# Ternary weights written as 16-bit integers and clipped in one pass, in a six-layer perceiver kernel on eight cores

### What is the reference?

```python
def _act_quant(x):                       # C (F alike, with 1e-5 as the floor)
    scale = 127.0 / jnp.clip(jnp.max(jnp.abs(x), axis=-1, keepdims=True), 0.0001, None)
    y = jnp.clip(jnp.round(x * scale), -128, 127) / scale

def _ternary_quant(w):                   # C: three matrices of 256 x 1024
    s = jnp.mean(jnp.abs(w))
    wq = jnp.round(jnp.tanh(w / (s + EPS))) * jnp.arctanh(s)

def weight_quant(w):                     # F: 24 matrices of 256 x 512
    scale = 1.0 / jnp.maximum(jnp.mean(jnp.abs(w)), EPS)
    return jnp.clip(jnp.round(w * scale), -1.0, 1.0) / scale

# D: softmax over 257 masked scores per head
```

### What was edited?

- The limits of a group become one size (C: 2 atanh(0.5) times the mean, F: the mean) and its reciprocal, one more dependent step on VectorE.
- `integers`: w times the reciprocal is written as 16-bit integers, one operation of one source (one for a group of C, two for one of F). `ternary`: one operation of one source clips both halves to -1..1 and writes bf16. Both on VectorE; GpSimd rounds nothing more.
- A slot of the ring is free after the integer write.
- In A the roundings stand in steps 2, 3, 4 and 6, not 3, 4, 5 and 7. Groups 13 and 14 move from E into steps 6 and 7 of D.
- The activations of C and F are rounded by an integer write in place of adding and subtracting a large constant.
- In D the custom operation takes the negated scores and their minimum, which is the bias itself; the negation goes, and the exponentials take scale -1.

```diff
-    A_MEANS, A_LOADS, A_ROUNDS = ..., {3: 3, 4: 4, 5: 5, 7: 6}, {3: 0, 4: 1, 5: 2, 7: 3}
-    A_LOWS = {2: 0, 3: 1, 4: 2, 6: 3}
+    A_MEANS, A_LOADS, A_ROUNDS = ..., {3: 3, 4: 4, 5: 5, 7: 6}, {2: 0, 3: 1, 4: 2, 6: 3}
-    ... D_ROUNDS = ..., {0: 8, 1: 9, 2: 10, 4: 11, 5: 12}
+    ... D_ROUNDS = ..., {0: 8, 1: 9, 2: 10, 4: 11, 5: 12, 6: 13, 7: 14}
...
         if g >= SLOTS:
-            eng.wait_ge(g_wt_ready.sem, g_wt_ready.at(g - SLOTS, 1))
+            eng.wait_ge(g_int_ready.sem, g_int_ready.at(g - SLOTS, 1))
...
+            size, inverse = f_ws[:, 0, m:m + 2], f_ws[:, 1, m:m + 2]
+            ins = dve.tensor_scalar(size, mean, n, EPS_W, ALU.mult, ALU.max)
+        ins.then_inc(g_size_ready.sem, 1)
+        dve.wait_ge(g_size_ready.sem, g_size_ready.at(g, 1))
+        dve.reciprocal(inverse, size).then_inc(g_limits.sem, 1)
...
-                ins = dve.tensor_scalar(g_neg[:, k, :], w[:, k, :], f_ws[:, 2, m:m + 1], None, ALU.is_lt)
...
-        ins = dve.scalar_tensor_tensor(to, w, limit, g_neg[:, k, :], ALU.is_gt, ALU.subtract)
+            ins = dve.tensor_scalar(g_int[:, k, :], w[:, k, :], f_ws[:, 1, m:m + 1], None, ALU.mult)
+        elif k == 0:
+            ins = dve.tensor_scalar(g_int[:, :, :], w, c_ws[:, 6, g:g + 1], None, ALU.mult)
...
+        dve.tensor_scalar(to, g_int[:, :, :], -1.0, 1.0, ALU.max, ALU.min).then_inc(g_wt_ready.sem, 1)
...
-                if b in A_LOWS:
-                    low_group(eng, A_LOWS[b])
...
-                tlink.link(dve, dve.tensor_scalar(flat, flat, hm[:, 6:7], MAGIC, ALU.mult, ALU.add))
+                tlink.link(dve, dve.tensor_scalar(hq[:, :], flat, hm[:, 6:7], None, ALU.mult))
-                dve.tensor_scalar(nh[:, :], flat, MAGIC, 127.0, ALU.subtract, ALU.min).then_inc(nh_ready.sem, 1)
+                dve.tensor_scalar(nh[:, :], hq[:, :], 127.0, None, ALU.min).then_inc(nh_ready.sem, 1)
...
-                    act.wait_ge(max_ready.sem, max_ready.at(b, u + 1))
+                    act.wait_ge(masked.sem, masked.at(b, 2 * u + 2))
-                                             accum_out=sm[j][:, g:g + 1])
+                                             scale=-1.0, accum_out=sm[j][:, g:g + 1])
...
-                                             scale=SCALE, scalar=NEG, op0=ALU.add, op1=ALU.max,
-                                             accum_out=mx[u][:, k:k + 1]).then_inc(masked.sem, 1)
-                dve.wait_ge(masked.sem, masked.at(b, 2 * u + 2))
-                dve.tensor_tensor(nm[u][:, :], zero[:, :], mx[u][:, :], ALU.subtract).then_inc(max_ready.sem, 1)
+                                             scale=-SCALE, scalar=-NEG, op0=ALU.add, op1=ALU.min,
+                                             accum_out=nm[u][:, k:k + 1]).then_inc(masked.sem, 1)
...
-            round_group(dve, D_MEANS[B - 2])
             step(0, prev=False, more2=False)
             step(NT - 1, more=False, more2=False)
-            low_group(dve, D_MEANS[B - 1])
-            round_half(dve, D_MEANS[B - 1], 0)
             scaled(NT - 1)
-            round_half(dve, D_MEANS[B - 1], 1)
             added(NT - 1)
```

More of the change, by code:

```diff
@@ L18 @@
 I32 = mybir.dt.int32
+I16 = mybir.dt.int16
 ALU = mybir.AluOpType
@@ L177, in put @@
         def put(self, name, shape, dt=F32):
-            at, width = self.top, 2 if dt == BF16 else 4
+            at, width = self.top, 2 if dt in (BF16, I16) else 4
             self.top = at + (int(np.prod(shape[1:])) * width + 31) // 32 * 32
@@ L218, in build @@
     SLOTS = 3
-    A_MEANS, A_LOADS, A_ROUNDS = {0: 0, 1: 1, 2: 2, 4: 3, 5: 4, 6: 5}, {3: 3, 4: 4, 5: 5, 7: 6}, {3: 0, 4: 1, 5: 2, 7: 3}
-    A_LOWS = {2: 0, 3: 1, 4: 2, 6: 3}
+    A_MEANS, A_LOADS, A_ROUNDS = {0: 0, 1: 1, 2: 2, 4: 3, 5: 4, 6: 5}, {3: 3, 4: 4, 5: 5, 7: 6}, {2: 0, 3: 1, 4: 2, 6: 3}
     B_MEANS, C_MEAN = (6, 7), 8
-    D_MEANS, D_LOADS, D_ROUNDS = {0: 9, 1: 10, 4: 11, 5: 12, 6: 13, 7: 14}, {1: 11, 2: 12, 3: 13, 4: 14}, {0: 8, 1: 9, 2: 10, 4: 11, 5: 12}
+    D_MEANS, D_LOADS, D_ROUNDS = {0: 9, 1: 10, 4: 11, 5: 12, 6: 13, 7: 14}, {1: 11, 2: 12, 3: 13, 4: 14}, {0: 8, 1: 9, 2: 10, 4: 11, 5: 12, 6: 13, 7: 14}
     f_shelf = Shelf(F_AT)
     f_wt = f_shelf.put("f_wt", [P, NW, WE], BF16)
-    f_ws = f_shelf.put("f_ws", [P, 3, NW])
+    f_ws = f_shelf.put("f_ws", [P, 2, NW])
     g_ring = f_shelf.put("g_ring", [P, SLOTS, 2, WE])
-    g_neg = f_shelf.put("g_neg", [P, 2, WE], BF16)
+    g_int = f_shelf.put("g_int", [P, 2, WE], I16)
     g_abs = f_shelf.put("g_abs", [P, 2, WE], BF16)
@@ L233, in build @@
     g_abs_sum, g_mean_psum, g_limits = signal("g_abs_sum", 2), signal("g_mean_psum"), signal("g_limits")
-    g_neg_done, g_wt_ready = signal("g_neg_done"), signal("g_wt_ready")
+    g_size_ready, g_int_ready, g_wt_ready = signal("g_size_ready"), signal("g_int_ready"), signal("g_wt_ready")
     def load_group(eng, g):
@@ L268, in limit_group @@
         if g < C_GROUPS:
[L269 to L272, removed]
+            n = 1.0 / (HID * FF)
+            dve.tensor_scalar(c_ws[:, 0, g:g + 1], mean[:, 0:1], n, None, ALU.mult)
@@ L273, in limit_group @@
+            size, inverse = c_ws[:, 1, g:g + 1], c_ws[:, 6, g:g + 1]
+            ins = dve.tensor_scalar(size, mean[:, 0:1], 1e-8 / n, 2.0 * ATANH_HALF * n, ALU.add, ALU.mult)
         else:
             n, m = 1.0 / (HID * IE), 2 * (g - C_GROUPS)
-            dve.tensor_scalar(f_ws[:, 0, m:m + 2], mean, n, EPS_W, ALU.mult, ALU.max)
-            dve.tensor_scalar(f_ws[:, 1, m:m + 2], mean, 0.5 * n, 0.5 * EPS_W, ALU.mult, ALU.max)
-            ins = dve.tensor_scalar(f_ws[:, 2, m:m + 2], mean, -0.5 * n, -0.5 * EPS_W, ALU.mult, ALU.min)
@@ L278, in limit_group @@
-        ins.then_inc(g_limits.sem, 1)
-    def low_group(dve, g):
-        w = g_ring[:, g % SLOTS, :, :]
[L283 to L290, removed]
-                ins = dve.tensor_scalar(g_neg[:, k, :], w[:, k, :], f_ws[:, 2, m:m + 1], None, ALU.is_lt)
-        ins.then_inc(g_neg_done.sem, 1)
@@ L294, in round_half @@
[L294 to L299, removed]
-            m = 2 * (g - C_GROUPS) + k
-            to, limit = f_wt[:, m, :], f_ws[:, 1, m:m + 1]
-        if k == 0:
-            dve.wait_ge(g_neg_done.sem, g_neg_done.at(g, 1))
-        ins = dve.scalar_tensor_tensor(to, w, limit, g_neg[:, k, :], ALU.is_gt, ALU.subtract)
-        if k == 1:
-            ins.then_inc(g_wt_ready.sem, 1)
+            size, inverse = f_ws[:, 0, m:m + 2], f_ws[:, 1, m:m + 2]
@@ new lines, in limit_group, with integers @@
+            ins = dve.tensor_scalar(size, mean, n, EPS_W, ALU.mult, ALU.max)
+        ins.then_inc(g_size_ready.sem, 1)
+        dve.wait_ge(g_size_ready.sem, g_size_ready.at(g, 1))
+        dve.reciprocal(inverse, size).then_inc(g_limits.sem, 1)
+    def integers(dve, g, k):
+        if k == 0:
+            dve.wait_ge(g_limits.sem, g_limits.at(g, 1))
+            if g > 0:
+                dve.wait_ge(g_wt_ready.sem, g_wt_ready.at(g, 0))
+        w = g_ring[:, g % SLOTS, :, :]
+        if g >= C_GROUPS:
+            m = 2 * (g - C_GROUPS) + k
+            ins = dve.tensor_scalar(g_int[:, k, :], w[:, k, :], f_ws[:, 1, m:m + 1], None, ALU.mult)
+        elif k == 0:
+            ins = dve.tensor_scalar(g_int[:, :, :], w, c_ws[:, 6, g:g + 1], None, ALU.mult)
+        if k == (1 if g >= C_GROUPS else 0):
+            ins.then_inc(g_int_ready.sem, 1)
@@ L308, in round_group, with ternary @@
+    def ternary(dve, g):
+        m = 2 * (g - C_GROUPS)
+        to = c_wt[:, g, :].rearrange("p (k e) -> p k e", k=2) if g < C_GROUPS else f_wt[:, m:m + 2, :]
+        dve.wait_ge(g_int_ready.sem, g_int_ready.at(g, 1))
+        dve.tensor_scalar(to, g_int[:, :, :], -1.0, 1.0, ALU.max, ALU.min).then_inc(g_wt_ready.sem, 1)
     def round_group(dve, g):
-        low_group(dve, g)
         for k in range(2):
-            round_half(dve, g, k)
+            integers(dve, g, k)
+        ternary(dve, g)
@@ L314, in round_pieces @@
     def round_pieces(dve, g):
-        return (lambda: low_group(dve, g), lambda: round_half(dve, g, 0), lambda: round_half(dve, g, 1))
+        return (lambda: integers(dve, g, 0), lambda: integers(dve, g, 1), lambda: ternary(dve, g))
     def keep_clock(pe, to, lhsT, rhs, products):
@@ L713, in step @@
                 if b in A_ROUNDS:
-                    round_half(dve, A_ROUNDS[b], 0)
+                    for k in range(2):
+                        integers(dve, A_ROUNDS[b], k)
                 if scores:
@@ L717, in step @@
                 if b in A_ROUNDS:
-                    round_half(dve, A_ROUNDS[b], 1)
+                    ternary(dve, A_ROUNDS[b])
             for b in range(3):
@@ L1207, in ternary_ffn @@
         cs = [sb(f"c_cs{j}", [P, 2]) for j in range(2)]
+        xq = sb("c_xq", [P, 2, HID], I16)
         nx = sb("c_nx", [P, 2, HID], BF16)
@@ L1216, in ternary_ffn @@
         out_scale = sb("c_out_scale", [P, NT])
+        hq = sb("c_hq", [P, FF], I16)
         nh = sb("c_nh", [P, FF], BF16)
@@ L1373, in quantised @@
                 for k in range(2):
```

(18 more changed lines are left out.)

### What did one profiled run look like?

The page is one execution under the profiler, slowest core; times in us unless marked ns, Lnnn a source line. Parts: engine busy times, 40 slices in busy tenths (PEclk is TensorE's granted clock), DMA queues, the critical chain, the costliest instruction groups (busy, mean ns, idle before and its releaser), DMA issues.

```text
span 391.2 us, 6219 instructions; the slowest of 8 cores (384.4 to 391.2 us)
## 1 busy us (share of the span) xinstructions
PE 291.9 (75%) x2045; PEld 208.5 (53%) x2045; DVE 277.1 (71%) x707; ACT 213.5 (55%) x531; POOL 113.9 (29%) x142
## 2 busy tenths in 40 slices
PE   1888999888966766975676687879768786748644
PEld 0776776656643543834374466557556663224333
DVE  1346688989793768779466999596307997596983
ACT  2118776577841144375133555796853761478971
POOL 1101281872621010121242444321104850441200
PEclk9989999999996686599566879699898979888986
DMA  7995111443020799330220044440000000000000
GB/s 156 278 222 193 32 29 30 138 139 112 6 74 35 230 284 276 109 110 0 100 55 16 13 134 134 137 135 2 0 2 0 13 16 4 1 0 2 1 13 13
DMA packets 21282, 31.73 MB, mean 81 GB/s; under 512 B 13506, under 2 KB 14980, under 8 KB 19204
## 3 DMA queue, kind: packets, MB, share of 16 engines
q1 hardware_dynamic: 19524, 18.77, 18.3%
q10 hardware_dynamic: 1728, 12.58, 9.8%
HBM read 30.52 MB, written 0.26 MB: 79 GB/s over the span
## 4 chain that ended last, share of the span: by engine, by line
DVE 35%; PE 33%; issue 11%; ACT 11%; DMA 6%; POOL 2%; ACTq 1%; SPq 0%; DVEq 0%; POOLq 0%
DMA g_ring<-in_g_w 4%; DVE f_wt L304 3%; PE ps L769 3%; PE ps L788 3%; DVE d_qs L1832 2%; PE ps L838 2%; DVE a_nm L644 2%; PE ps L819 2%; DMA a_wqk<-in_a_wqk 2%; PE ps L804 2%; PE ps L874 2%; PE ps L2006 2%; PE ps L2863 2%; ACT g_abs L251 2%; DVE d_st L1866 2%
## 5 line engine op out<-in xcount | busy, mean ns | idle before, releaser
L523 ACT ACTIVATE a_pr<-ps,a_nm 128x257 f32<-128x257 f32 x64 | 29.8, 477 | 14.3 <-DVE a_nm L644 14.3
L251 ACT ACTIVATE g_abs<-g_ring 128x1024 bf16<-128x1024 f32 x30 | 31.3, 1050 | 5.2 <-DVE c_wt L304 3.5
L304 DVE SCALAR_TENSOR_TENSOR f_wt<-g_ring,f_ws,g_neg 128x1024 bf16<-128x1024 f32 x24 | 31.0, 1311 | 0.3
L1768 ACT ACTIVATE d_pr<-d_st,d_nm 128x257 f32<-128x257 f32 x32 | 16.0, 502 | 25.5 <-DVE d_nm L1870 25.5
L1984 PE MATMUL ps<-d_kc,d_qc 128*128 128x257 f32 x64 | 21.9, 474 | 4.5 <-POOL d_qc L1687 3.3
L157 POOL TENSOR_TENSOR rstd_all<-std_all,neg_half 128x2 f32<-128x2 f32 x6 | 4.3, 718 | 71.8 <-DVE std_all L150 71.8
L2863 PE MATMUL ps<-f_wt,f_nxT 128*128 128x512 bf16 x64 | 19.0, 435 | 6.7 <-DVE f_act L2753 4.9
L644 DVE TENSOR_REDUCE a_nm<-ps 128x2 f32<-128x514 f32 x32 | 21.8, 682 | 0.0
L838 PE MATMUL ps<-ident,a_pr 128*128 128x128 f32 x128 | 19.9, 279 | 0.5 <-DVE a_pT L652 0.5
L652 DVE COPY a_pT<-ps 128x512 f32<-128x512 f32 x24 | 16.3, 686 | 5.2 <-PE ps L838 5.2
L287 POOL TENSOR_SCALAR g_neg<-g_ring,c_ws 128x2048 bf16<-128x2048 f32 x3 | 16.3, 5442 | 9.4 <-DVE c_wt L304 9.4
(11 more groups left out here) (359 smaller groups left out, 841.1 us busy)
## 6 DMA issues: line engine op xcount, KB each, us to landing
g_ring<-in_g_w ACTq DMA_DIRECT2D x12, 1024.0 KB, 5.3
g_ring<-in_g_w SPq DMA_DIRECT2D x3, 1024.0 KB, 5.1
a_cT<-in_ctx SPq DMA_DIRECT2D x8, 257.0 KB, 4.4
d_cT<-in_ctx SPq DMA_DIRECT2D x8, 257.0 KB, 3.9
d_wo<-in_d_wo SPq DMA_DIRECT2D x1, 2048.0 KB, 14.9
a_wqk<-in_a_wqk SPq DMA_DIRECT2D x2, 512.0 KB, 7.8
d_wuq<-in_d_wuq SPq DMA_DIRECT2D x1, 768.0 KB, 5.5
b_wqk<-in_b_wqk SPq DMA_DIRECT2D x1, 512.0 KB
```

What stands on the lines that cost most here:

```text
L251: act.activation(g_abs[:, k, :], g_ring[:, g % SLOTS, k, :], ACT.Abs, accum_out=g_asum[:, 2 * g + k:2 * g + k + 1]).then_inc(g_abs_sum.sem, 1)
L304: ins = dve.scalar_tensor_tensor(to, w, limit, g_neg[:, k, :], ALU.is_gt, ALU.subtract)
L523: ins = act.activation(pr[j][:, g, :], ps[:, S_BANK[u % 2] + k, S:LK], ACT.Exp, bias=nm[j][:, g:g + 1], accum_out=ssum[j][:, 0, g:g + 1])
```

### How long did it take before?

| | |
|---|---|
| median of 3 runs (lowest to highest) | 397.46 us (394.99 to 399.17) |
| the profiled execution, its own time; span of its slowest core | 393.25 us; 391.2 us |
| VectorE, TensorE, ScalarE, GpSimd busy, share of the span | 71%, 75%, 55%, 29% |
| chain of waits that ended last | VectorE 35%, TensorE 33%, ScalarE 11%, issue 11%, DMA 6%, GpSimd 2% |
| A, 16 to 127 us: TensorE, VectorE, ScalarE, GpSimd busy | 93.9, 82.8, 65.8, 43.1 us |
| D, 192 to 296 us: the same | 78.9, 70.6, 59.8, 30.1 us |
| E, 296 to 332 us: the same | 28.5, 32.0, 17.9, 18.1 us |
| granted TensorE clock in A, D, E, F | 0.95, 0.84, 0.86, 0.84 |
| VectorE idle in D before its operations at 276.50 and 279.11 us | 2.28, 2.12 us |
| B: the load of group 7, issue to landing | 133.90 to 149.60 us; ScalarE idle 1.72 us before it |

### Faster or slower?

The edit saved 3.0% of the run time.

The changed kernel takes 384.64 us (median of 4 runs, 383.41 to 386.42), the kernel before 396.53 us measured with it: a ratio of 0.970 (95% interval 0.961 to 0.979), 11.9 us less.

A forecast was written before the change was run, and what follows sets the result against it. VectorE was taken to set the pace in the latent attention, with TensorE taking over early. Terms 5 + 1 - 0.5 + 2 + 1 + 0.5 + 1.4 = 10.4 us gave 387 us; forecast 388 us, 380 to 395.

The forecast's parts named there:

- the latent attention: Layer D: 1 us for each of five rounding steps, 1 us for the shorter score chain, 0.5 us charged for moved groups.
- the adapter attention: Layer A: earlier rounding and ring slots free after the integer write mostly remove ScalarE's 3.5 us loss, worth 2 us.
- the self-attention: Layer B: an earlier load is worth 1 us at most.
- the ternary feed-forward: Layer C: the 16-bit clips give 0.5 us.
- the truth attention: Layer E: 5.1 us of rounding ahead of late scores; 0.7 us to win there, as much again at its end, 1.4 us.
- the experts: Layer F: the prediction's sum has no term for it.
- The price of a group: VectorE rounding in the latent attention: 2.1 to 2.8 us a group after the change, 1.15 to 1.85 us less.
- The two groups moved into the last steps of the latent attention: Groups 13 and 14 enter steps 6 and 7 of D, where VectorE has gaps over 2 us; charged 0.5 us.
- a clock lowered by denser matmuls: Whole kernel: it may keep part of the gain; summed time 387 us, forecast 388 us.
- The strongest way to the other side: Rounding: 16-bit integer operations run like the two-source form, 5.1 us a group, about 404 us; chance of slower 0.07.

### Why the prediction held in total and missed in its terms

The forecast was 388 us, 380 to 395; the change gave 384.64 us, 11.9 us less where 9 to 10 were expected.

The main cause is the new arithmetic of the weight rounding: a group costs VectorE 2.2 us in place of 3.9. This arithmetic alone, at the old places in the program, took 389.0 us against 396.6 us, 7.6 of the 11.9 us. The places are not the main cause: the changed kernel with all roundings moved back to their old places took 384.97 us, 0.3 us more. And the old three operations put on VectorE at the new places took 398.2 us, more than the kernel before. Taking only the negation out of the kernel before gave 4.4 us (2 to 7 by the interval), of which 1.9 us are seen in the latent attention. The new rounding of the activations was not run by itself.

That the total came out so near is in part luck. Term by term, forecast and measured: the adapter attention 2 and 5.1 us, the self-attention 1 and -0.9, the ternary feed-forward 0.5 and 0.4, the latent attention 5.5 and 3.9, the truth attention 1.4 and 0.8, the experts 0 and 1.2. The sums are 10.4 and 10.5 us, with misses of 1.2 to 3.1 us on both sides.

**The price of a group: right.** The prediction priced the integer writes like the compares, 1.39 us for two, and the clip at 0.7 or 1.39 us. The writes took 0.75 us each and the clip 0.70 us for 2,048 columns, so a group costs 2.2 us in place of 3.9. The prediction left open whether the 16-bit clip runs twice as fast again; it does. The Trainium skill, "VectorE: DVE Perf Modes", section "What auto-detection actually checks", says that an operation of one source can take four elements a cycle where source and destination both lie in SBUF, every tensor is 16 bits wide with a step of one, and the sizes of the outer dimensions fit. The trace agrees for 16-bit integers in and bf16 out, with 0.70 us for 2,048 columns against the 0.69 us that 1,024 columns took from f32.

**The latent attention: VectorE's pace right, the gain of the steps wrong.** The prediction said that VectorE sets the pace and gave each of five steps with a rounding 1 us, because TensorE would take over. Steps 0 and 1 gained 1.8 and 2.3 us (core 0): TensorE wasn't the next limit there. In step 1 VectorE is still busy for 7.3 of 7.4 us, and TensorE for 6.2. Steps 4 and 5 gained 0.2 us each. In step 5 TensorE was busy for 10.1 us of 10.8 before and of 10.6 after, so VectorE did not set its pace; in step 4 VectorE was busy for 7.7 of 8.1 us before, with ScalarE at 7.1, and what took over there is open. Steps 2 and 3 together lost 0.8 us to a wait that the prediction didn't name: the exponentials need a buffer that small copies still read. In the kernel before, these copies had landed 2.0 us after the last of them was issued (core 0); in the changed kernel they landed 5.3 us after. What changed is the order of the issues. The 1 MB load of the weights was issued 1.8 us (step 2) and 0.6 us (step 3) behind the last copy before, and 0.2 and 1.1 us ahead of it now, as ScalarE issues it behind exponentials that come sooner after faster scores. With the new rounding alone in the old kernel every core has the same two waits, so the rounding brings them. With a third buffer steps 2 and 3 fell by 2.2 and 1.9 us, the layer from 100.1 to 96.0 us and the kernel to 380.1 us. So the layer gave 3.9 us where 5.5 were forecast, and 4.1 more were to be had behind one wait.

**The two groups moved into the last steps of the latent attention: right.** They were to cost 0.5 us there. The layer took 100.1 us with them and 99.9 us with the roundings at their old places.

**The adapter attention: too small, and the wrong reason.** The prediction gave it 2 us, for ScalarE's 3.5 us of waiting to load the ring, and put it down to the earlier places and to slots that come free sooner. Without the part up to the first scores, which varies from core to core, the layer gave 5.1 us. With the new arithmetic at the old places the wait was gone as well and the seven steps took 74.2 us, against 74.8 with the new places and 76.7 before. What the earlier places gave is the end of the layer, 13.8 in place of 15.9 us, since no rounding stands in the last step. VectorE's own saving is small here, as GpSimd did the compare before: a group of the feed-forward layer costs VectorE 2.0 us in place of 2.7. Which part of the arithmetic shortened the steps (less work on VectorE, GpSimd's compare of 5.4 us gone, a slot free sooner) wasn't separated.

**The self-attention: no gain.** An earlier load was to give 1 us. The load no longer held ScalarE up, but the layer took 30.1 us in place of 29.2: its last products ran at a lower granted clock. Core 6 in the window from 146 to 154 us, near the end of the layer in both kernels (busy us of TensorE, its weight loads, VectorE, ScalarE, GpSimd; then granted clock, DMA share, GB/s). Before:

```profile
146.00:154.00 8.00, 5.07 (x23) 3.12 (x23) 7.39 (x18) 3.40 (x7) 0.00 (x0) 0.80 1.00 280
```

After:

```profile
146.00:154.00 8.00, 6.81 (x24) 4.64 (x24) 4.64 (x10) 3.93 (x8) 0.00 (x0) 0.50 1.08 289
```

About as many products, 24 against 23, take 1.7 us more at 0.50, the level of 1.2 GHz. This is not the risk that the prediction named, a clock lowered by denser matmuls. In both kernels the clock of this core fell at about 143 us, behind two microseconds (140 to 142) in which TensorE was busy for 0.7 to 0.8 us; before it rose again at about 149 us, and after it stayed down to the end of the layer. How much of the layer is run at the lower level differs between cores of one execution. The mean granted clock of the layer is 0.73 to 0.80 on all eight cores before, and 0.67 on six of eight cores after. In the kernel with only the negation taken away, whose code is the old one up to this layer, it is 0.67 on three of eight and the layer takes 29.7 us. So about half of the 0.9 us appears without the change, and why the clock stayed down on more cores is open.

**The truth attention: right in kind.** The prediction said that its 5.1 us of rounding stood in idle time and that 1.4 us could be won; 0.8 us were. VectorE now waits 5.4 us for the first scores. With the new arithmetic and the two roundings still in this layer it took 35.4 us against 35.3, so moving them away gave 0.1 us. Single cores of the changed kernel lie between 33.8 and 37.7 us, which is more than the whole term.

**The experts** were forecast unchanged and gave 1.2 us. The kernel before with only the negation taken away, which leaves this layer alone, shows 58.4 us there too, against 59.4 in the profile of before, but its truth attention is 1.0 us longer. Both layers together take 95.5 us in these two kernels, 93.6 us with the rounding alone and 93.5 us in the changed kernel. So some 2 us of these two layers come with the rounding. Which of its operations or waits gave them is open.

**The strongest way to the other side**, integer operations at the pace of two sources (404 us), didn't happen.

### What carries over to other kernels?

Price an operation by its form before its count: a compare and two operations of two sources on f32 cost 3.9 us where two integer writes and one 16-bit clip of one source cost 2.2 us, and this was worth more than where the work stood. When the engine that sets the pace gets faster, look at what else gates the next instruction, above all the reuse of a buffer that a small DMA still reads, and at whether a large load is now issued ahead of that small DMA: here it held 4.1 us of one layer, which a third buffer released. And work moved out of idle time of the engine, however large in its busy time, gives next to nothing: two roundings of 5.1 us in all moved out of the truth attention gave it 0.1 us.

### What did the runs show of the hardware?

- A 16-bit integer write from f32 costs VectorE what a compare to bf16 did: 0.75 us for 1,024 columns, 1.28 us for 2,048 in one instruction. From 16-bit integers to bf16, 2,048 columns took 0.70 us, and 1,024 took 0.43 us where f32 to bf16 took 0.69 us.
- The clip of 256 columns took GpSimd 0.86 us from 16-bit integers and 1.08 us from f32. The same clip took VectorE 0.23 and 0.29 us. GpSimd's compare of 2,048 columns took 5.4 us, VectorE's 1.3 us.
- How long the small copies of the latent attention take to land depends on the load beside them. They are four copies of 128 single elements inside SBUF, issued from one queue, with a 1 MB load from another engine's queue beside them. In the traces of the seven kernels with two buffers, eight cores each, the load was issued up to 1.1 us ahead of the last copy in 111 cases, and the copies landed 4.5 to 6.5 us after it; it was issued 0.55 us or more behind in 89 cases, and they landed after 1.9 to 2.0 us. Between the two both times occur. The Trainium skill, "DMA: Bandwidth & Descriptors", section "Queues, rings and completion order", says that each DMA engine takes turns between its queues packet by packet, by which a small copy beside a large load need not wait for all of it. No run here shows how the two interleaved; with the load ahead, the copies shown at step 2 landed 0.1 us after it.
- The first loads of the kernel set a start that differs by up to 9 us between cores and executions (28.8 to 38.0 us to the first reduction of the scores), which is more than most terms of this change. Layers have to be compared one by one, not by their distance from the start.
- The same code can run at either clock level: in the self-attention of the kernel before without the negation, the mean granted clock was 0.67 on three cores and 0.73 to 0.80 on the others.
